# A three-layer graph network on one core: VectorE reads the product bank ahead of making the next targets at odd window ends

## The edit

At an odd end (`w1 & 1`) VectorE made the targets of the next end and then called `finish`; now it calls `finish` first and makes the targets behind it, ahead of `add_halves`. At an even end the order stays as it was. Both branches now hold their own copy of the code that makes targets.

```diff
                 def window_end(w1):
 
-                    targets_of_end(L, w1, w1 + 1, w1 + 1)
                     with dve.If((w1 & 1) > 0):
                         with dve.If(w1 > FIN_AT):
                             finish(L, tile_at(w1, FIN_AT))
                         dve.nop()
+                        targets_of_end(L, w1, w1 + 1, w1 + 1)
                         add_halves(L, w1, 0)
                     with dve.Else():
+                        targets_of_end(L, w1, w1 + 1, w1 + 1)
                         if L != 1:
                             with dve.If(w1 > NORM_AT):
                                 norm(L, tile_at(w1, NORM_AT))
```

## What the kernel has to compute

```python
def _gcn_conv(x, edge_index, W, b):
    ...
    norm = dinv[src] * dinv[dst]
    xw = x @ W
    out = jax.ops.segment_sum(norm[:, None] * xw[src], dst, num_segments=N)
    return out + b
...
def sage_conv(x, src, dst, Wl, Wr, b, num_nodes):
    summed = jax.ops.segment_sum(x[src], dst, num_segments=num_nodes)
    cnt = jax.ops.segment_sum(jnp.ones(...), dst, num_segments=num_nodes)
    mean = summed / jnp.maximum(cnt, 1.0)[:, None]
    return mean @ Wl.T + x @ Wr.T + b
...
x = _layernorm(x + _gcn_conv(x, ...) + (t_emb @ Wt + bt))
h = jax.nn.relu(sage_conv(x, src, dst, Wl1, Wr1, b1, n))
x = _layernorm(x + sage_conv(h, src, dst, Wl2, Wr2, b2, n))
```

## The kernel as it stood

| | |
|---|---|
| time, median of 3 runs | 2886.27 us (2882.48 to 2888.83) |
| the profiled execution | 2885.13 us, span 2883.4 us |
| PE (TensorE matmul) busy | 2596.7 us, 90% |
| POOL (GpSimd) busy | 1951.1 us, 68% |
| DVE (VectorE) busy | 1148.3 us, 40% |
| ACT (ScalarE) busy | 551.8 us, 19% |
| chain that ended last | PE 63%, issue 13%, POOL 11%, DMA 9%, DVE 2% |
| mean granted clock of TensorE | 0.972 |

### Its profile

The page is one execution under the profiler, slowest core; times in us unless marked ns, Lnnn a source line. Parts: engine busy times, 40 slices in busy tenths (PEclk is TensorE's granted clock), DMA queues, the critical chain, the costliest instruction groups (busy, mean ns, idle before and its releaser), DMA issues.

```text
span 2883.4 us, 54697 instructions
## 1 busy us (share of the span) xinstructions
PE 2596.7 (90%) x9822; PEld 969.5 (34%) x9823; DVE 1148.3 (40%) x2471; ACT 551.8 (19%) x1265; POOL 1951.1 (68%) x2042
## 2 busy tenths in 40 slices
PE   7566778899999989999999999998999999998998
PEld 6422222222233333333333333333333333332333
DVE  8653444344455541222233333442223333444444
ACT  0200111122222221111121122221111221222222
POOL 1077777777777736667777777764666777777774
PEclk9997898999999999999999999999999999999999
DMA  5576777888888857677788888876767777777775
GB/s 200 182 206 198 206 213 217 245 247 245 267 254 252 250 156 211 203 218 233 243 248 255 254 252 253 253 243 216 218 197 214 230 233 235 234 235 231 229 232 168
DMA packets 230235, 654.19 MB, mean 227 GB/s; under 512 B 39294, under 2 KB 40912, under 8 KB 230182
## 3 DMA queue, kind: packets, MB, share of 16 engines
q0 software_dynamic: 161280, 528.61, 62.5%
q1 hardware_dynamic: 46356, 84.02, 8.1%
q10 hardware_dynamic: 22578, 41.30, 4.2%
HBM read 602.43 MB, written 52.15 MB: 227 GB/s over the span
## 4 chain that ended last, share of the span: by engine, by line
PE 63%; issue 13%; POOL 11%; DMA 9%; DVE 2%; DVEq 1%; ACT 0%; POOLq 0%; SPq 0%; ACTq 0%
PE sum_ps L1339 28%; PE prod_ps L1333 13%; PE root_ps L1350 11%; POOL raw L559 10%; PE dense_ps L1366 4%; DMA raw<-rows,idx_ring 4%; DMA raw<-table,idx_ring 3%; PE aggT_ps L1324 1%; PE selfT_ps L1384 1%; PE root_ps L1221 1%; DMA selfbuf<-rows 1%; DMA table<-stage 1%; PE sum_ps L1344 1%; PE root_ps L1281 1%; DVE oh_hi L611 0%
## 5 line engine op out<-in xcount | busy, mean ns | idle before, releaser
L559 POOL DMA_INDIRECT raw<-rows,idx_ring x1344 | 1278.2, 951 | 559.4 <-issue 451.8
L1339 PE MATMUL sum_ps<-raw,oh 128*64 128x512 f32 x4032 | 1005.9, 619 | 102.5 <-DMA raw<-table,idx_ring 38.1
L559 POOL DMA_INDIRECT raw<-table,idx_ring x672 | 663.1, 987 | 255.2 <-issue 236.0
L1333 PE MATMUL prod_ps<-W_left,aggT 128*128 128x512 f32 x1176 | 550.2, 611 | 20.2 <-issue 9.7
L1339 PEld LDWEIGHTS sum_ps<-raw,oh 128*64 128x64 f32 x4032 | 271.4, 140 | 698.8 <-issue 697.4
L940 DVE TENSOR_TENSOR oh<-iota_ps,dst_rel 128x512 f32<-128x512 f32 x253 | 174.9, 691 | 627.1 <-PE sum_ps L1339 594.1
L1350 PE MATMUL root_ps<-W_right,selfT 128*128 128x512 f32 x784 | 367.0, 611 | 24.8 <-issue 13.3
L1098 ACT ACTIVATE half_sum<-sum_ps 64x512 f32<-64x512 f32 x294 | 174.4, 593 | 920.9 <-PE sum_ps L1344 837.8
L1339 PE MATMUL sum_ps<-raw,oh_next 128*64 128x512 f32 x1176 | 319.4, 622 | 0.3 <-issue 0.3
L1333 PEld LDWEIGHTS prod_ps<-W_left,aggT 128*128 128x128 f32 x1176 | 216.6, 194 | 241.3 <-issue 231.8
L1350 PEld LDWEIGHTS root_ps<-W_right,selfT 128*128 128x128 f32 x784 | 142.6, 192 | 239.8 <-issue 224.7
(11 more groups left out here) (215 smaller groups left out, 1399.9 us busy)
## 6 DMA issues: line engine op xcount, KB each, us to landing
selfbuf<-rows ACTq DMA_DIRECT2D x101, 256.0 KB
raw<-rows,idx_ring POOLq DMA_INDIRECT x1344, 3.7
selfbuf<-table ACTq DMA_DIRECT2D x50, 256.0 KB
rows<-X SPq DMA_DIRECT2D x49, 256.0 KB
rows<-hbuf SPq DMA_DIRECT2D x49, 256.0 KB
X<-rows SPq DMA_DIRECT2D x49, 256.0 KB, 4.6
out<-X SPq DMA_DIRECT2D x48, 256.0 KB
table<-stage SPq DMA_DIRECT2D x21, 512.0 KB, 4.5
```

The source lines that it names most:

```text
L559: nc.gpsimd.indirect_dma_start(out=raw[:, n, j, :], out_offset=None, in_=tables[L][:, :], in_offset=bass.IndirectOffsetOnAxis(ap=idx_ring[ ...
L1333: last = mm(product(L, t1), aggT[:, k * P:(k + 1) * P], W[0][:, k, :], start=(k == 0), stop=(k == KD - 1))
L1339: return mm(sum_ps[j * H:(j + 1) * H, bank:bank + D], of[:, j, :], raw[:, n, j, :], start=fresh, stop=False, skip_group_check=True)
```

## Forecast, written ahead of the run

The prediction took TensorE to bound the kernel where the change acts, at the ends of node windows. Of 8.4 us of waits 4.0 us stays and about 4.4 us goes: 2886.3 - 4.4 = 2881.9 us, predicted 2882 us, between 2876 and 2889.

## On the chip

About level: a run takes 0.2% less time than it did.

| | before | after |
|---|---|---|
| time, median of 22 runs each | 2885.56 us (2876.17 to 2890.98) | 2879.43 us (2874.34 to 2883.74) |
| the profiled execution's span | 2883.4 us | 2876.6 us |
| DVE busy | 1148.3 us | 1132.3 us |
| mean granted clock of TensorE | 0.972 | 0.966 |

The ratio is 0.998, with a 95% interval of 0.9974 to 0.9987: the change makes the kernel faster by 6.1 us (3.8 to 7.5 us by the interval). The clock is no part of it; in the profile after it was the lower one. The change adds a line to the kernel, so lines of TensorE and ScalarE go up by one: the product is L1334, the transposition L1325, the sums L1340.

A forecast was written before the change was run, and what follows sets the result against it.

The forecast's parts named there:

- That this wait is on the path: At even ends TensorE's weight product waits for the read of the product bank, 8.4 us in 18 waits, on the path.
- That 4.0 us of the 8.4 us stay as ordinary issue, and 4.4 us go: Ahead of the weight product: 18 starts keep 0.22 us of issue each, 4.0 us; about 4.4 us of waits goes.
- That the shift is up to 1.28 us: At each of 147 odd ends the read moves forward by up to 1.28 us, the targets back by about as much.
- That the later targets cost nothing: Targets moved back by about 1.28 us have 3.67 us of weight product to spare at the next even end.
- The rival by which the later targets cost 9 us: Later targets or one-hot rows hold TensorE up at 7 of 147 odd ends, 1.3 us each, 2891 us; slower: 0.08.

## Looking back

### Why the prediction was right

The forecast was 4.4 us less, from TensorE's waits for the read of the product bank; measured were 6.1 us less (3.8 to 7.5), 2879.43 us against 2885.56 us in 22 runs each. The main cause is the one forecast: VectorE reads the one bank of weight products 1.6 us earlier in its work at an odd end, and TensorE's weight product at the next even end hardly waits for it any more (8.4 us in 18 waits before, 2.1 us in 2 after). That the order brings the gain, and that a later read costs time, is shown. How much of the 6.1 us comes from this wait is not. (`agg` below is the sum of rows that VectorE puts together at a window's end and TensorE then transposes; `oh_next` are the targets of the next end, which VectorE makes from a copy of the destinations, once it has loaded the end's group number into a register.) The forecast gave a chance of 0.61 to a change within 0.2% and 0.31 to a larger gain; the measured 0.21% lies at that border.

- **That this wait is on the path.** It is, for the kernel as a whole. With 1.2 us of further VectorE work at every odd end ahead of the read, which then came 0.90 us later, the waits for the read rose from 8.4 to 36.1 us and the kernel took 2905.94 us, 22.1 us more than before. With the same work behind the read it took 2885.90 us, 6.8 us more than the changed kernel. And with the code copied into both branches but the old order kept, it took 2884.64 us, ratio 0.9993 (0.9985 to 1.0002), with 13.0 us of waits for the read.
- **Where the wait alone does not set the time.** With 0.6 us of further VectorE work at every odd end, too little to delay the read, the old order took 2883.98 us with 8.7 us of waits for the read and the new order 2883.46 us with 1.4 us: those waits went and no gain can be told. The fastest kernel, with the group number loaded first and the normalisation last, took 2874.39 us with 8.6 us of them. And in the trace with the read 0.90 us later, the second layer had 7.2 us more of such waits and took 914.6 us, against 911.9 to 914.5 us in three other traces of the old order.
- **That 4.0 us of the 8.4 us stay as ordinary issue, and 4.4 us go.** The idle time ahead of the product fell from 20.2 to 15.0 us, 5.2 us, so the term was small by 0.8 us. In three traces of the old order that had the read in its old place that sum was 20.2 to 23.3 us, in five of the new order, with the load of the group number left where it was, 14.0 to 15.0 us.
- **That the shift is up to 1.28 us.** It was 1.6 us by the median: the copy had 0.7 us of idle time in front of it, for the load of a group number, and the read has 0.38 us, so it gained that difference too.
- **That the later targets cost nothing.** They did not hold up TensorE's matmuls with `oh_next`, which had one idle gap of 0.26 us ahead of them, as before. The weight loads that read `oh_next`, which overlap the matmuls, waited more (22.8 us in 34 waits, 5.9 us in 12 before), but so they did with the code copied and the old order kept (32.7 us in 47). The rival by which the later targets cost 9 us did not happen.
- **What the forecast left out.** The change has a price that the sum did not have: the waits of the transposition for `agg` rose from 1.4 to 5.1 us, in four waits at the ends of the first and the third layer, where windows end close together. A TensorE that comes earlier waits there for VectorE instead: at the end of the first layer six waits for the read or `agg`, 6.0 us, became three of 4.8 us. Besides, the copies of the code in the branches leave VectorE idle in front of the copy for 0.95 us at odd and 1.09 us at even ends by the median (0.71 and 0.72 us before), 285.5 us in all in place of 242.0 us. With the copies alone it was 322.5 us, and the waits for `agg` were 1.6 us, so this idle time by itself did not bring those waits.
- **Where the time went by layer.** These are figures of single traces, from the last weight product of one layer to that of the next. The second layer took 914.5 us before, and 912.9 and 911.9 us in two other kernels with the old order; with the new order it took 909.4, 910.2, 910.7 and 907.6 us. The third took 915.7 us before, and 914.1 and 914.8 us in those two; with the change it took 910.7 and 910.2 us, but 915.9 and 914.5 us in the other two kernels with the new order. In the first layer single traces differ by 5 us within one order (882.5 to 887.1 us for the change itself), so that nothing can be read there; it also has the larger part of the new waits for `agg`.

The books don't close. 5.2 us gained ahead of the product, less 3.7 us more of waits for `agg`, is 1.5 us, and 6.1 us (at least 3.8 us) were measured. That the forecast of 4.4 us lies near them is therefore partly luck: it had no term for `agg`, and something that it did not have either made up for that. Of the 6.8 us between the two profiled spans only 2.7 us are idle time of TensorE; the rest is in its busy time (2596.7 and 2592.4 us), which differs by 16 us over the traces whatever the order and can't be assigned. In the second layer the gain is 3 to 4 us, where only 1.7 us of waits for the read stood. Part of the rest may lie in which gathered rows TensorE finds ready when it comes earlier; no run shows it. With two product banks, and 1.5 us of waits for the read left, the new order still had the lower median (2894.66 against 2899.27 us), with overlapping intervals. What the order gives beyond the wait for the bank stays open.

### What to carry to other kernels

Where an engine off the critical path does several things at one point, put first the one whose consumer asks first; look for it in the bottleneck engine's waits, since busy shares (40% here) don't show it. Then look for where the wait goes: the bottleneck engine comes earlier to its next meeting point and may wait there, as it did for `agg` here (1.4 to 5.1 us). Look also at what the edit does to the small idle gaps: a register load behind a branch is exposed. Loading first gave a median 2 us lower here (2877.0 against 2879.1 us), which the noise doesn't separate from no gain. Before a delay is used as a test, make sure that it delays: two comparisons of 0.3 us disappeared in a branch's gap, and with six the read moved by 0.90 us.

### What the runs showed of the hardware that was not expected

- Work put ahead of a branch on VectorE can be free: two comparisons (0.6 us) between the targets and the branch to the read moved the read by 0.08 us, because they took the place of 0.38 us of idle time and were themselves overlapped; six moved it by 0.90 us.
- A register load costs VectorE more than its tensor work beside it. The rows of the load of the group number, before (durations ns: lowest, median, highest), all on the engine's sequencer:

```profile
L908 DVEq FUSED_REGOPS  x295: 183/197/231, 144.4 to 2868.1; - x148
L908 DVEq TENSOR_LOAD <-end_at x295: 300/313/991, 143.4 to 2867.8; - x148
```

  0.31 and 0.20 us pass before the copy of 0.17 us that needs the number.
- A branch on VectorE costs more when it jumps. The row of the inner branch ahead of the read, before:

```profile
L923 DVEq COMPARE_BRANCH  x147: 43/52/72, 195.1 to 2865.6; - x147
```

  It took 52 ns by the median. In the trace the engine's next sequencer instruction starts 86 ns (median) behind its start where the branch falls through to the read, and 208 ns where it jumps over it (6 ends). The Trainium skill, in "Advanced Engine Details and Errata", Control Flow Timing, puts a compare-and-branch at about 108 ns. This trace does not agree: the row lasts about half as long, and the distance to the next instruction is shorter or much longer, by the way the branch goes.
- A product bank picked at run time cost the product's start 0.14 us (0.36 in place of 0.22 us) and the read's 0.14 us (idle 0.49 in place of 0.35 us by the median), so that the idle time ahead of the product rose from 20.2 to 23.4 us although the waits for the read fell from 8.4 to 1.5 us.
